# State space product behind the second third of the feed-forward, gate turned in the seventh block

## The chip, the cores and the metric

One core of a Trainium2 chip. The metric is device microseconds of one launch.

## The reference, cut to what matters

Batch 64, 128 heads (positions), width 1024. Three layers, all in float32:

```
h  = s4d_kernel(log_dt, x, B, ...)            # 128 heads: 2*Re(sum_n C*V), V = exp(dtA * l), l < 1024
h  = concat([cls_tok, h], axis=1)             # 129 rows of 1024 per batch item
h1 = h  + (y + D*u), y = u convolved with K (causal, along the width), u = layernorm(h)
h2 = h1 + base + lora:
     n = layernorm(h1)
     base = n @ W_base.T + b_base
     gate = sparsemax(n @ W_router.T + b_router)              # 8 experts
     lora = sum_e gate_e * (n @ lora_A[e]) @ lora_B[e]        # rank 16
```

In the kernel's names the tile after the state space layer is h1 and the tile after the convolution is h2.

## The kernel before, in words

The 128 heads are worked two at a time with the 64 batch items: a tile is 128 partitions (2 heads x 64) by 1024. Tile 0 is the class token, tiles 1 to 64 are the heads; `steps` (L297) runs steps 0 to 65 on every engine, most in a hardware loop of two steps, the first three and last five written out. In step t the kernel convolves tile t, and does the feed-forward of tile t-1 (`feed`) and the state space product of tile t+1 (`nxt`); `cur`, `feed`, `nxt`, `more` say which of these a step has. There is no planner: each engine has its own written order, and semaphores tie them.

Each float32 matrix product is three passes over halves: hi*hi, lo*hi, hi*lo (`three`, L455 to L459). ScalarE rounds a tile to its hi half, and VectorE or POOL subtracts for the lo half.

Order of TensorE in a step (L545 to L615): the triangle into both banks of p_a and the u product into the end of p_b (convolution of tile t; waits for h1hi and h1lo); the first third of the feed-forward (`feed_forward` with c = 0; waits for h2hi, h2lo, and `fin` of two tiles ago; it holds the low-rank and router columns); the state space product into all of p_b (`h1T`, waits for g_split, q_split, u_out); the second and the last third; the low-rank products (wait for `hw_split`, L605). A third is eight blocks (k) of three matmuls. Inside the last third, ahead of block 2, the gated low-rank row `hw` is transposed into the first 128 columns of p_b (L623 to L627, sem hwT); that waits for `gated` and for h1lo of the next tile, since h1_lo is read from the same columns.

ScalarE in a step (L753 to L812): turned h1 back into words (L762), g_hi (L712), x to PSUM (L707), u_y (L773), cut of h2 into halves (L777), copy of the state space product (L722) and its rounding (L717, sem h1hi), u_hi (L665), cut of h1 (`part_h1`, L726, sem h1cut), hw_hi (L793, waits hwT), waves (L660), turned h2 back (L807) and its rounding (L810, sem h2hi), q_hi (L702).

VectorE in a step (L1185 to L1272): statistics of h1, centre and residual, statistics of h2, `gate_step` (L1161 to L1170, sem gated), first finish, `low_h1` (L1183, sem h1lo), eight `phases` instructions (L1126 to L1136), hw_lo (L1266, waits hw_split), the two `products` (L1156, sem g_prod), three finishes (sem fin).

POOL in a step (L923 to L965): q_lo, rstd1, g_lo, q (make_q), turn_l, h2_bias, rstd2, u (L835) and u_lo, powers (L883 to L890, waits waves), `make_g` (L909, sums the two products, waits g_prod), h2_lo (L964, waits h2hi, sem h2lo). SyncE: x loads, transposing DMAs of h2 (waits h2cut) and h1 (waits h1cut), stores (wait fin).

Of the kernel before, what the change touches and what calls it, by code (L numbers as in the profile page):

```python
# [7 lines left out]
F32 = mybir.dt.float32  # L8
# [4 lines left out]
ACT = mybir.ActivationFunctionType  # L13
# [14 lines left out]
NC = len(CUTS) - 1  # L28
# [94 lines left out]
def build(nc, a, out, dbg=None):  # L123
    with ExitStack() as ctx:
# [58 lines left out]
        hw_hi, hw_lo = sb("hw_hi", [P, P], F32R), sb("hw_lo", [P, P], F32R)  # L183
# [20 lines left out]
        S = {n: sem(n) for n in names}  # L204
# [81 lines left out]
        u_psum, hw_psum = p_b[:, 6 * P:8 * P], p_b[:, 0:P]  # L286
# [36 lines left out]
        mul, add, sub = ALU.mult, ALU.add, ALU.subtract  # L323
# [163 lines left out]
        def _(pe):  # L487
# [57 lines left out]
            def step(t, par, turn):  # L545
                n = t if isinstance(t, int) else None
                cur, feed, nxt = n is None or n <= TILES, n is None or n >= 1, n is None or n < TILES
                prv = 1 - par
                if cur:
                    pe.wait_ge(S["h1hi"], t + 1)  # L550
                    pe.wait_ge(S["h1lo"], t + 1)
                    if feed:
                        pe.wait_ge(S["h2_s"], 2 * t)
                    if n == 1:
                        pe.wait_ge(S["h2_t"], 1)
                    triangle(pe, 0, True, True).then_inc(S["y_mm"], 1)
                    if n == 0:
                        turn_w(4)
                    if n == 1:
                        turn_w(7)  # L560

                    triangle(pe, 1, True, False)
                    if n == 0:
                        pe.wait_ge(S["t_sum_hi_s"], 1)
                        pe.wait_ge(S["t_sum_done"], 1)
                    for i in range(2):
                        for x, out_block, at in ((2 + i, 4, 1 - i), (i, 6, 3 - i)):
                            last = three(pe, p_a[:, out_block * P:(out_block + 2) * P], h1_hi[:, x, :], h1_lo[:, x, :],  # L570
                                         t_sum_hi[:, at * P:(at + 2) * P], t_sum_lo[:, at * P:(at + 2) * P],
                                         False, i == 1 and out_block == 6)
                    if n == 0:
                        turn_w(5)
                    pe.wait_ge(S["u_split"], t + 1)
                    for i in range(2):
                        last = three(pe, u_psum, u_hi[:, i * P:(i + 1) * P], u_lo[:, i * P:(i + 1) * P],
                                     t_hi[:, (4 - i) * P:(6 - i) * P], t_lo[:, (4 - i) * P:(6 - i) * P], i == 0, i == 1)
                    last.then_inc(S["y_mm"], 1)
                if n == 1:  # L580
                    pe.wait_ge(S["w_hi_s"], NB)
                    pe.wait_ge(S["w_lo_s"], NB)
                    pe.wait_ge(S["ar_done"], 1)
                if feed:
                    pe.wait_ge(S["h2hi"], t)
                    pe.wait_ge(S["h2lo"], t)
                    feed_forward(t, prv, 0, n)
                if nxt:
                    pe.wait_ge(S["u_out"], t + 1)
                    pe.wait_ge(S["g_split"], t + 1)  # L590
                    pe.wait_ge(S["q_split"], t + 1)
                    for h in range(TH):
                        g_of = [g[:, h, :, :].rearrange("p a c -> p (a c)") for g in (g_hi, g_lo)]
                        last = three(pe, p_b[:, h * 512:(h + 1) * 512], q_hi[:, h, :], q_lo[:, h, :], *g_of, True, True)
                    last.then_inc(S["h1T"], 1)
                if n == 0:
                    turn_w(6)
                    pe.wait_ge(S["h2_s"], 2)
                    for k in range(NB):
                        last = pe.transpose(p_a[:, k * P:(k + 1) * P], h2[:, k * P:(k + 1) * P], ident)  # L600
                    last.then_inc(S["h2_tr"], 1)
                if feed:
                    feed_forward(t, prv, 1, n)
                    feed_forward(t, prv, 2, n)
                    pe.wait_ge(S["hw_split"], 2 * t)  # L605
                    if n == 1:
                        pe.wait_ge(S["lb_done"], 1)
                    for c in range(NC):
                        bank, w = product(c)
                        at = c * 512 + (AR if c == 0 else 0)  # L610
                        o = slice(w.start - AR if c else 0, w.stop - AR)
                        if c == 0:
                            pe.wait_ge(S["base0"], t)
                        three(pe, p_f[:, at:bank.stop], hw_hi[:, :], hw_lo[:, :], lb_hi[:, o], lb_lo[:, o], c == 0, True)\
                            .then_inc(S["o_mm"], 1)  # L615

            def feed_forward(t, prv, c, n):

                if n is None or n >= 2:
                    pe.wait_ge(S["fin"], NC * (t - 2) + c + 1)  # L620
                bank, w = product(c)
                for k in range(NB):
                    if c == 2 and k == 2:  # L623
                        pe.wait_ge(S["gated"], t)
                        if n is None or n < TILES:
                            pe.wait_ge(S["h1lo"], t + 2)
                        pe.transpose(hw_psum, hw[:, :], ident).then_inc(S["hwT"], 1)  # L627
                    last = three(pe, p_f[:, bank], h2_hi[:, prv, k, :], h2_lo[:, prv, k, :], wa_hi[:, k, w], wa_lo[:, k, w],
                                 k == 0, c == 0 and k == NB - 1)
                if c == 0:  # L630
                    last.then_inc(S["ar_mm"], 1)
# [5 lines left out]
        def _(act):  # L637
# [24 lines left out]
            def high_u(t):  # L662

                act.wait_ge(S["u_done"], t + 1)
                act.activation(u_hi, u, ACT.Copy).then_inc(S["u_hi_s"], 1)  # L665
# [59 lines left out]
            def part_h1(t):  # L725
                act.activation(h1_halves[:, :, :], halves_of(flat_t(h1_t)), ACT.Copy).then_inc(S["h1cut"], 1)  # L726
# [26 lines left out]
            def step(t, par, turn):  # L753
                n = t if isinstance(t, int) else None
                cur, feed, nxt = n is None or n <= TILES, n is None or n >= 1, n is None or n < TILES
# [22 lines left out]
                if nxt:  # L778
                    take_h1(t + 1, p_b)
                    if n == 0:  # L780
                        act.wait_ge(S["h2_tr"], 1)
                        act.activation(flat_t(h2_t), p_a[:, :], ACT.Copy).then_inc(S["h2_t"], 1)
                    high_u(t + 1)
                    part_h1(t + 1)
                if n == 0:
                    high_w(6)
                    act.wait_ge(S["ar_cent"], 1)
                    act.activation(wa_hi[:, :, 0:AR], ar_raw, ACT.Copy).then_inc(S["ar_hi_s"], 1)
                if feed:
                    act.wait_ge(S["hwT"], t)  # L790
                    if n is None or n >= 2:
                        act.wait_ge(S["o_mm"], NC * (t - 1))
                    act.activation(hw_hi[:, :], hw_psum, ACT.Copy).then_inc(S["hw_split"], 1)  # L793
                if n == 2:
                    act.wait_ge(S["size_rest"], 2)
                    act.activation(spare, spare, ACT.Exp).then_inc(S["rest_done"], 1)
# [216 lines left out]
        def _(dve):  # L1013
# [45 lines left out]
            k, r, p, two = (t[:, 0:H] for t in (exp_k, exp_r, exp_p, exp_two))  # L1059
# [121 lines left out]
            def low_h1(t, bank):  # L1181
                dve.wait_ge(S["h1hi"], t + 1)
                dve.tensor_tensor(by_head(h1_lo), by_head_psum(bank), by_head(h1_hi).bitcast(F32), sub).then_inc(S["h1lo"], 1)  # L1183

            def step(t, par, turn):  # L1185
                n = t if isinstance(t, int) else None
# [58 lines left out]
                    finish(prv, 0, False).then_inc(S["base0"], 1)  # L1245
                if nxt:
                    low_h1(t + 1, p_b)
                if n == 0:
                    dve.scalar_tensor_tensor(out=ar_raw, in0=bcast(p_s[:, 256:256 + AR], 1, NB), scalar=-1.0 / L, in1=ar_raw,
                                             op0=mul, op1=add).then_inc(S["ar_cent"], 1)  # L1250
                    low_w(6)
                    dve.wait_ge(S["ar_hi_s"], 1)
                    dve.tensor_tensor(wa_lo[:, :, 0:AR], ar_raw, wa_hi[:, :, 0:AR].bitcast(F32), sub).then_inc(S["ar_done"], 1)
# [7 lines left out]
                                          mul).then_inc(S["size_rest"], 1)  # L1261
                if n is None or n < TILES - 2:
                    phases(t + 3)
                if feed:
                    dve.wait_ge(S["hw_split"], 2 * t - 1)
                    dve.tensor_tensor(hw_lo[:, :], hw_psum, hw_hi[:, :].bitcast(F32), sub).then_inc(S["hw_split"], 1)  # L1266
                if more:
                    products(t + 2, par)
                if feed:
# [43 lines left out]
```

## Time and profile before

| what | us |
|---|---|
| median of 2 runs | 1488.7 (1487.86 to 1489.54) |
| profiled execution, time | 1487.21 |
| profiled execution, span | 1485.4 |
| busy TensorE / VectorE / ScalarE / POOL | 1428.2 / 1199.8 / 985.4 / 1080.7 |

The span is what the profiler saw of the execution; 1.8 us lie around it. Busy time of TensorE includes the pipelined tails of its matmuls. Times in the timelines are counted from the start of the span; a line holds start, duration, engine, line of the kernel, operation, output and inputs, and in brackets idle time of the engine before it and what ended that.

### The profile page before, as it was taken

Reading aid. Unit: us, or ns where it says so; the run is one execution under the profiler, and the core shown is the slowest. Engines: PE = TensorE matmul, PEld = TensorE weight load, DVE = VectorE, ACT = ScalarE, POOL = GpSimd, SP = SyncE. Lnnn points to the kernel's source line nnn. Section 1 sums busy time; section 2 is a strip of 40 time slices with the busy share of each in tenths; the row PEclk is TensorE's granted clock in tenths of the full one; section 3 lists DMA queues with packets and bytes.
Section 4 is the critical chain, followed back from the end, with each engine's and each line's share of the span. In section 5 each row is a group of like instructions: output and inputs, shape, how many; then the busy total and the mean of one; then the engine's idle time right before and its main releaser. Section 6 shows DMA issues by size and latency. Waiting matters only on the chain.

```text
span 1485.4 us, 26117 instructions
## 1 busy us (share of the span) xinstructions
PE 1428.2 (96%) x8487; PEld 1379.4 (93%) x8487; DVE 1199.8 (81%) x2418; ACT 985.4 (66%) x960; POOL 1080.7 (73%) x1278
## 2 busy tenths in 40 slices
PE   3688999999999999999999999999999999999998
PEld 3488999999999999999999999999999999999997
DVE  8778888888888888888888888888888888888863
ACT  7466676676667666766666676667666766766661
POOL 6566777877877787778778777877787777778751
PEclk7789999999999999999999999999999999999999
DMA  6023333333333333333333333333333333333331
GB/s 218 21 54 64 79 75 76 79 90 75 78 78 88 78 78 78 79 77 79 86 74 78 78 88 78 78 78 82 78 80 81 74 78 78 88 77 78 71 86 43
DMA packets 288981, 117.90 MB, mean 79 GB/s; under 512 B 269945, under 2 KB 278658, under 8 KB 288962
## 3 DMA queue, kind: packets, MB, share of 16 engines
q1 hardware_dynamic: 288962, 117.67, 32.7%
q8 instruction: 10, 0.16, 0.1%
q14 instruction: 9, 0.07, 0.0%
HBM read 16.71 MB, written 33.82 MB: 34 GB/s over the span
## 4 chain that ended last, share of the span: by engine, by line
PE 90%; DVE 6%; ACT 1%; issue 1%; POOL 0%; DMA 0%; DVEq 0%; ACTq 0%; POOLq 0%
PE p_f L457 20%; PE p_f L458 20%; PE p_f L459 20%; PE p_a L457 6%; PE p_a L459 6%; PE p_a L458 6%; PE p_b L457 3%; PE p_b L459 3%; PE p_b L458 3%; PE p_a L474 2%; DVE h_halves L335 1%; PE p_b L627 1%; DVE top_sums L1164 0%; DVE st L1141 0%; DVE h_t L331 0%
## 5 line engine op out<-in xcount | busy, mean ns | idle before, releaser
L457 PE MATMUL p_f<-wa_hi,h_hi 128*128 128x386 f32 (+1 forms) x1560 | 537.0, 344 | 7.4 <-POOL h_lo L964 5.2
L458 PE MATMUL p_f<-wa_lo,h_hi 128*128 128x386 f32 (+1 forms) x1560 | 530.6, 340 | 0.0
L459 PE MATMUL p_f<-wa_hi,h_lo 128*128 128x386 f32 (+1 forms) x1560 | 530.0, 340 | 0.0
L1141 DVE BATCH_NORM_STATS2 st<-h 128x6 f32<-128x512 f32 x260 | 167.3, 685 | 181.1 <-ACT h L762 174.5
L457 PEld LDWEIGHTS p_f<-wa_hi,h_hi 128*128 128x128 f32 x1560 | 295.6, 190 | 11.0 <-issue 8.0
L458 PEld LDWEIGHTS p_f<-wa_lo,h_hi 128*128 128x128 f32 x1560 | 295.3, 189 | 3.0
L459 PEld LDWEIGHTS p_f<-wa_hi,h_lo 128*128 128x128 f32 x1560 | 294.1, 189 | 0.0
L777 ACT ACTIVATE h_t<-h 128x2048 uint16<-128x2048 uint16 x64 | 122.4, 1912 | 174.6 <-DVE h L1202 174.6
L909 POOL TENSOR_TENSOR g_a<-g_a,g_b 128x1024 f32<-128x1024 f32 x64 | 153.9, 2405 | 47.8 <-DVE g_b L1156 47.8
L883 POOL TENSOR_TENSOR power<-wave,size 128x128 f32<-128x128 f32 x64 | 29.5, 462 | 206.3 <-ACT wave L660 206.3
L964 POOL TENSOR_TENSOR h_lo<-h_t,h_hi 128x1024 fp32r<-128x1024 f32 x65 | 156.3, 2405 | 13.9 <-ACT h_hi L810 13.9
L948 POOL TENSOR_TENSOR h_bias<-h,biases 128x1024 f32<-128x1024 f32 x65 | 155.9, 2398 | 12.2 <-DVE h L1202 12.2
L807 ACT ACTIVATE h_t<-h_turned 128x2048 uint16<-128x2048 uint16 x64 | 162.9, 2545 | 0.3 <-DMA h_turned<-h_t 0.3
L762 ACT ACTIVATE h<-h_turned 128x2048 uint16<-128x2048 uint16 x64 | 162.7, 2542 | 0.0
L921 POOL TENSOR_TENSOR g_lo<-g_a,g_hi 128x1024 fp32r<-128x1024 f32 x64 | 153.6, 2400 | 0.5 <-ACT g_hi L712 0.5
L1164 DVE TENSOR_TENSOR top_sums<-biases,top 128x64 f32<-128x64 f32 x65 | 149.3, 2297 | 2.2
L457 PE MATMUL p_a<-t_hi,h_hi 128*128 128x512 f32 (+2 forms) x390 | 138.4, 355 | 1.6 <-DVE h_lo L1183 1.6
L458 PE MATMUL p_a<-t_lo,h_hi 128*128 128x512 f32 (+2 forms) x390 | 132.4, 340 | 0.0
L459 PE MATMUL p_a<-t_hi,h_lo 128*128 128x512 f32 (+2 forms) x390 | 132.4, 339 | 0.0
L726 ACT ACTIVATE h_halves<-h_t 128x2048 uint16<-128x2048 uint16 x64 | 121.3, 1896 | 0.0
L1178 DVE SCALAR_TENSOR_TENSOR res<-p_f,rstd,h_bias 128x250 f32<-128x250 f32 (+2 forms) x195 | 104.7, 565 | 0.2
L1196 DVE SCALAR_TENSOR_TENSOR p_a<-neg_cum,mv,p_a 128x512 f32<-128x512 f32 x130 | 92.2, 752 | 11.0 <-PE p_b L459 3.1
(217 smaller groups left out, 3139.2 us busy)
## 6 DMA issues: line engine op xcount, KB each, us to landing
out<-res SPq DMA_DIRECT2D x129, 256.0 KB, 3.0
x_in<-in_x SPq DMA_DIRECT2D x64, 128.0 KB, 2.1
early<-in_w_base SPq DMA_DIRECT2D x4, 512.0 KB, 9.7
h_bias<-in_w_base SPq DMA_DIRECT2D x2, 512.0 KB, 5.7
res<-in_w_base SPq DMA_DIRECT2D x2, 512.0 KB, 7.7
h_turned<-h_halves SPq DMA_TRANSPOSE x64, 3.7
h_turned<-h_t SPq DMA_TRANSPOSE x64, 3.7
biases<-in_biases SPq DMA_DIRECT2D x1, 552.0 KB, 11.9
```

The source lines that it names most:

```text
L457: pe.matmul(o, x_hi, y_hi, start=start, stop=False)
L458: pe.matmul(o, x_hi, y_lo, start=False, stop=False)
L459: return pe.matmul(o, x_lo, y_hi, start=False, stop=stop)
L762: act.activation(halves_of(h1[:, :]), h1_turned[:, :, :].rearrange("p (r k) c -> p r (k c)", r=2), ACT.Copy)\
L777: act.activation(h2_halves.rearrange("p (r l) -> p r l", r=2), halves_of(h2[:, :]), ACT.Copy).then_inc(S["h2cut"], 1)
L807: act.activation(halves_of(flat_t(h2_t)), h2_turned[:, :, :].rearrange("p (r k) c -> p r (k c)", r=2), ACT.Copy)\
L909: pool.tensor_tensor(flat(g_a), flat(g_a), flat(g_b), ALU.add).then_inc(S["g_done"], 1)
L921: pool.tensor_tensor(flat(g_lo), flat(g_a), flat(g_hi).bitcast(F32), ALU.subtract).then_inc(S["g_split"], 1)
L948: pool.tensor_tensor(h2_bias[:, par, :], h2[:, :], bias, ALU.add).then_inc(S["h2b"], 1)
L964: pool.tensor_tensor(h2_lo[:, par, :, :], h2_t[:, :, :], h2_hi[:, par, :, :].bitcast(F32), ALU.subtract)\
L1141: ins = dve.bn_stats(st[:, s, half, :], src[:, 512 * half:512 * half + 512])
L1164: then(dve.tensor_tensor(top_sums[:, :, :], sparse[:, 0:E * E].rearrange("p (k i) -> p k i", k=E), bcast(top[:, :], 1, E), mul))
```

## The change

TensorE does the second third ahead of the state space product, and transposes the gate ahead of block 6 (the seventh) of the last third instead of block 2. ScalarE rounds the transposed gate (hw_hi) ahead of `part_h1` instead of behind it. VectorE subtracts for hw_lo right behind `low_h1`, ahead of `phases`, instead of behind them. POOL and SyncE keep their order.

```diff
@@ TensorE, step @@
                     feed_forward(t, prv, 0, n)
+                if feed:
+                    feed_forward(t, prv, 1, n)
                 if nxt:
                     pe.wait_ge(S["u_out"], t + 1)
                     pe.wait_ge(S["g_split"], t + 1)
...
                 if feed:
-                    feed_forward(t, prv, 1, n)
                     feed_forward(t, prv, 2, n)
                     pe.wait_ge(S["hw_split"], 2 * t)
@@ TensorE, feed_forward @@
                 for k in range(NB):
-                    if c == 2 and k == 2:
+                    if c == 2 and k == 6:
                         pe.wait_ge(S["gated"], t)
@@ ScalarE, step @@
                     high_u(t + 1)
+                if feed:
+                    act.wait_ge(S["hwT"], t)
+                    if n is None or n >= 2:
+                        act.wait_ge(S["o_mm"], NC * (t - 1))
+                    act.activation(hw_hi[:, :], hw_psum, ACT.Copy).then_inc(S["hw_split"], 1)
+                if nxt:
                     part_h1(t + 1)
                 if n == 0:
                     high_w(6)
                     act.wait_ge(S["ar_cent"], 1)
                     act.activation(wa_hi[:, :, 0:AR], ar_raw, ACT.Copy).then_inc(S["ar_hi_s"], 1)
-                if feed:
-                    act.wait_ge(S["hwT"], t)
-                    if n is None or n >= 2:
-                        act.wait_ge(S["o_mm"], NC * (t - 1))
-                    act.activation(hw_hi[:, :], hw_psum, ACT.Copy).then_inc(S["hw_split"], 1)
@@ VectorE, step @@
                     low_h1(t + 1, p_b)
+                if feed:
+                    dve.wait_ge(S["hw_split"], 2 * t - 1)
+                    dve.tensor_tensor(hw_lo[:, :], hw_psum, hw_hi[:, :].bitcast(F32), sub).then_inc(S["hw_split"], 1)
...
                     phases(t + 3)
-                if feed:
-                    dve.wait_ge(S["hw_split"], 2 * t - 1)
-                    dve.tensor_tensor(hw_lo[:, :], hw_psum, hw_hi[:, :].bitcast(F32), sub).then_inc(S["hw_split"], 1)
```

## Rows read from the trace of the kernel before

**Rows 1.** The page: the chain that ended last, and an issue row of DMAs (median us to landing).

```profile
PE 90%; DVE 6%; ACT 1%; issue 1%; POOL 0%; DMA 0%; DVEq 0%; ACTq 0%; POOLq 0%
...
h_turned<-h_halves SPq DMA_TRANSPOSE x64, 3.7
```

**Rows 2.** Timeline of TensorE over one tile in the middle.

```profile
799.80 0.40 PE L457 MATMUL p_a<-t_hi,h_hi 128*128 128x512 f32 x1
...
805.54 0.34 PE L457 MATMUL p_f<-wa_hi,h_hi 128*128 128x386 f32 x1
...
809.79 0.39 PE L457 MATMUL p_b<-g_hi,q_hi 128*128 128x512 f32 x1
...
811.19 0.34 PE L457 MATMUL p_f<-wa_hi,h_hi 128*128 128x388 f32 x1
...
815.48 0.34 PE L457 MATMUL p_f<-wa_hi,h_hi 128*128 128x386 f32 x1
...
816.54 0.29 PE L627 MATMUL p_b<-ident,hw 128*128 128x128 f32 x1
...
819.87 0.28 PE L457 MATMUL p_f<-lb_hi,hw_hi 128*128 128x250 f32 x1
...
821.29 0.40 PE L457 MATMUL p_a<-t_hi,h_hi 128*128 128x512 f32 x1
```

**Rows 3.** Timeline of ScalarE over the same tile and into the next.

```profile
811.39 1.03 ACT L722 ACTIVATE h_t<-p_b 128x1024 f32<-128x1024 f32 x1 [0.62 <-PE p_b L459]
812.45 1.06 ACT L717 ACTIVATE h_hi<-h_t 128x1024 fp32r<-128x1024 f32 x1
...
814.93 1.90 ACT L726 ACTIVATE h_halves<-h_t 128x2048 uint16<-128x2048 uint16 x1
816.96 0.28 ACT L793 ACTIVATE hw_hi<-p_b 128x128 fp32r<-128x128 f32 x1
...
822.54 2.55 ACT L762 ACTIVATE h<-h_turned 128x2048 uint16<-128x2048 uint16 x1
```

**Rows 4.** Timeline of VectorE over the same tile.

```profile
815.23 1.22 DVE L1183 TENSOR_TENSOR h_lo<-p_b,h_hi 128x1024 fp32r<-128x1024 f32 x1
816.36 0.22 DVE L1126 TENSOR_TENSOR turn_f<-planes_t,powers 128x64 f32<-128x64 f32 x1
...
818.35 0.28 DVE L1266 TENSOR_TENSOR hw_lo<-p_b,hw_hi 128x128 fp32r<-128x128 f32 x1
818.55 1.21 DVE L1156 TENSOR_TENSOR g_a<-p_x,uw 128x1024 f32<-128x1024 f32 x1
```

**Rows 5.** Timeline of POOL at the end of that tile.

```profile
823.33 2.41 POOL L964 TENSOR_TENSOR h_lo<-h_t,h_hi 128x1024 fp32r<-128x1024 f32 x1
```

**Rows 6.** Timelines of the fourth tile: POOL, TensorE, VectorE, TensorE.

```profile
135.52 2.38 POOL L964 TENSOR_TENSOR h_lo<-h_t,h_hi 128x1024 fp32r<-128x1024 f32 x1
...
138.16 0.44 PE L457 MATMUL p_f<-wa_hi,h_hi 128*128 128x386 f32 x1 [1.63 <-POOL h_lo L964]
...
149.71 1.22 DVE L1183 TENSOR_TENSOR h_lo<-p_b,h_hi 128x1024 fp32r<-128x1024 f32 x1
...
150.98 0.33 PE L627 MATMUL p_b<-ident,hw 128*128 128x128 f32 x1 [0.93 <-DVE h_lo L1183]
```

**Rows 7.** Timelines near the end: TensorE, ScalarE, VectorE, TensorE.

```profile
1459.06 0.27 PE L627 MATMUL p_b<-ident,hw 128*128 128x128 f32 x1
...
1459.37 0.28 ACT L793 ACTIVATE hw_hi<-p_b 128x128 fp32r<-128x128 f32 x1 [4.88 <-PE p_b L627]
...
1459.68 0.29 DVE L1266 TENSOR_TENSOR hw_lo<-p_b,hw_hi 128x128 fp32r<-128x128 f32 x1 [2.93 <-ACT hw_hi L793]
...
1466.09 0.41 PE L457 MATMUL p_f<-wa_hi,h_hi 128*128 128x386 f32 x1 [2.16 <-issue]
```

**Rows 8.** Stretches: length, busy (instructions) of five engines, granted clock, DMA share, GB/s.

```profile
86.00:94.00 8.00, 4.93 (x19) 4.97 (x20) 6.50 (x12) 3.55 (x4) 7.84 (x9) 0.79 0.05 16
126.75:129.12 2.37, 0.00 (x1) 0.01 (x1) 2.13 (x11) 2.12 (x1) 0.00 (x0) 1.00 0.54 122
```

## The prediction

> **What bounds the kernel now.** I read the chain that ended last first: it is TensorE for 90% of the span and nothing else counts [rows 1]. Then the timeline of TensorE over one tile in the middle: the triangle starts at 799.80, the next one at 821.29, so a tile costs 21.49 us, and between the two every matmul starts when the one before it has streamed [rows 2]. Sixty tiles of this kind are nearly the whole span. So moving matmuls about can't shorten a tile; the change can only take away short stalls of the first tiles, or make stalls where there are none. The question is how much slack the other engines have. I read that from their timelines over the same tile.
>
> Two waits stand close to TensorE. The first third of the feed-forward needs the low half of the turned h2. POOL writes it; the write that starts at 823.33 ends at 825.74 [rows 5]. The third that needs it starts 21.49 after 805.54, at 827.03 [rows 2]. Slack: 1.29 us. The other is the turning of the gate (the transpose into the first columns of p_b), which must wait until VectorE has read those columns for h1_lo: that read begins at 815.23 and is over, at 1.22 us [rows 6], at 816.45; the transpose starts at 816.54 [rows 2, 4]. VectorE then does the eight phase instructions from 816.36 [rows 4], the two products, and POOL adds them and, only after that, writes the low half of h2. That is one in-order line from "p_b was read" to "feed-forward may start". I call its start Tr (the start of the transpose) and its end F (the start of the next first third).
>
> **The change part by part.** *The state space product goes behind the second third.* It now starts at 809.79, and the second third takes 815.48 - 811.19 = 4.29 us [rows 2], so the product and all that follows from it is 4.29 us later. TensorE's own work is the same.
>
> *The gate is turned in the seventh block instead of the third.* Eight blocks are some 4.3 us, so four blocks are about 2.1 us. That gives VectorE time, but less than the 4.29 us that the product lost.
>
> From F to Tr in the new order, step by step: first third 809.79 - 805.54 = 4.25; second third 4.29; product's start to ScalarE's copy of it 811.39 - 809.79 = 1.60; to the rounding 1.06; the rounding itself 1.06 [rows 2, 3]; hand-over to VectorE some 0.03; h1_lo 1.22, and the transpose 0.05 behind its end, as in the fourth tile, where it did wait (149.71 + 1.22, then 150.98) [rows 6]. Sum 13.56. A first third that had to wait also starts slower, since its weights come after the wait (0.44 us for a matmul that else takes 0.34) [rows 2, 6]: 0.08 more. Total 13.64.
> Without that wait, TensorE would reach the seventh block 4.33 + 4.29 + 1.40 + 3.19 = 13.21 after F (six blocks at 0.53). So it waits 0.43 there.
>
> *ScalarE rounds the gate ahead of cutting h1, VectorE subtracts it ahead of the phases.* Both were behind other work. Now ScalarE stands idle until the transpose is through, and VectorE until ScalarE is, and behind them on their queues stand the cut of h1, the wave and the turned h2, and the phases, products and finishes. From Tr on: transpose to ScalarE 0.31 (1459.06 to 1459.37) or 0.42 (816.54 to 816.96); ScalarE to VectorE's subtraction 1459.68 - 1459.37 = 0.31; the next instruction of VectorE 0.20 later (818.35 to 818.55) [rows 2 to 4, 7]. So the phases begin 0.93 after Tr, where before they began 0.18 ahead of it. From the phases' start to the end of POOL's write it was 825.74 - 816.36 = 9.38; the subtraction no longer stands between, less 0.20: 9.18. From that end to TensorE 0.26 (135.52 + 2.38 to 138.16 in the fourth tile) [rows 4 to 6]. Tr to F: 0.93 + 9.18 + 0.26 = 10.37 (10.26 with the shorter step).
>
> TensorE by itself needs from Tr to F: transpose and two blocks 1.24, the low-rank products 821.29 - 819.87 = 1.42, the next tile's convolution 805.54 - 799.80 = 5.74 [rows 2], together 8.40. It will wait 10.37 - 8.40 = 1.97 us. The tile becomes 13.64 + 10.37 = 24.01 us, 2.52 more than 21.49: 1.97 at the feed-forward, 0.43 at the transpose, and restarts.
>
> Does anything hide it? POOL's line could be shorter only if its sum of the products stood behind the write of h2; it doesn't. Does anything make it worse? The low-rank product needs the gate's low half 0.31 + 0.31 + 0.29, some 0.9 to 1.0, after Tr; the last two blocks take 1.2: covered, by 0.2. ScalarE's cut of h1 (1.90) ends some 2.5 after Tr, ahead of the wave, which the phases hold until 3.0; with SyncE's transposing DMA (3.7 to landing [rows 1]) h1 is there at 6.3, and ScalarE wants it 6.18 behind the phases' start (822.54 - 816.36) [rows 3, 4], at 7.1. The stores are issued behind the last finish, at about 6.9, so they don't meet that DMA; SyncE's queue is otherwise as before. VectorE could do h1_lo no sooner than its row of gate work lets it: 815.23 - (822.54 - 21.49) = 14.18 behind ScalarE's copy of h1, that is 21.3 behind Tr [rows 3, 4]; the rounded h1 comes 12.34 behind F, at 22.7. With 1.4 us of slack this is the next limit, and not reached. The finishes of a tile end at Tr + 6.9, ahead of F.
>
> *How often.* Phases are made in steps 1 to 61, so 61 x 2.52 = 153.7 us. Step 62 has products but no phases (8 instructions, 2.1 us), which leaves the wait at the transpose, 0.5; step 63 both in small, 0.9. In step 64 the transpose is 2.1 later, ScalarE takes the turned h2 only behind it, and TensorE already waits there: the last first third starts at 1466.09 after 2.16 of idling [rows 7]: 2.1. In the first tiles TensorE already waits (1.63 in the fourth [rows 6]), so the new stalls partly stand on old ones and partly last in full, as the change also lets the third tile's subtraction pass the long size work: -4 to +5, taken as 0. Sum 153.7 + 0.5 + 0.9 + 2.1 = 157.2. On the profiled execution, 1487.2 us (span 1485.4 and 1.8 around it), that is 1644.4; the median of the runs is 1.5 above it. Predicted 1646.
>
> **The rivals.** *Clock.* Each tile will hold an idle stretch of 2.0 us. For: from 86 to 94, where TensorE worked only 4.93 of 8 us and its idle time lay in one piece with a few matmuls in it, the mean granted clock was 0.79, a mix of the levels 1.2 and 2.4 GHz [rows 8]. Against: in the idle 126.75 to 129.12 the clock stayed 1.00 [rows 8], and 2.16 idle near the end left the next matmul at 0.41 us [rows 7]. Were it to fall in each tile as it did there, the clock lost is 0.21 x 8 = 1.7 us of full speed, and the way from F to Tr takes it in full: 61 x 1.7 = 104, 1750 us. [...] The row at 126.75 speaks for the other reading.
>
> *Not slower.* POOL's write of h2 keeps its place in time, and all that the change moves is slack. It decides at 1.29 us: if the phases start less than that later against TensorE than now, no stall comes and the time is 1489, perhaps 2 less, as the third tile's subtraction passes the size work. For: three of the four edits only reorder work that has slack of its own. Against: even if the transpose didn't have to wait, four blocks of 0.53 put it at 816.54 + 2.13 = 818.67, and the phases 0.93 behind it, at 819.60, 3.24 later than the 816.36 of now; that would have to be off by two and a half times.
>
> *Only the transpose waits.* If POOL were to finish the products' sum ahead of time, only 0.43 stays at 63 transposes: 27 us, 1516. For it the rows give no instruction that could be skipped.
>
> **How the numbers follow.** Forecast 0.82; clock 0.08; only the transpose 0.04; not slower 0.03; the rest 0.03 for a wait that I have overlooked and that adds. The forecast's own range is set by hand-overs (0.1 each, six of them: 0.6 x 61 = 37 us either way at worst) and the first tiles: 1609 to 1683. It holds the time 8 in 10, so it is the range. A measurement of this kernel tells 2%, 30 us, from no change: slower by more 0.94, within 2% 0.05, faster 0.01.
>
> **What would show it.** Right: tiles 24.0 us apart; TensorE idle about 1.9 ahead of the first third, released by POOL's write of h2, and 0.4 ahead of the transpose, released by VectorE's h1_lo; the gate's rounding and subtraction each waiting on the engine before; VectorE idle ahead of the subtraction; granted clock 1.00. Wrong: no stall at the first third (then POOL's line has slack that I missed), a stall at the low-rank product (the 0.2 cover is gone), a stall at the transpose over 1 us (VectorE's gate work is the limit), or a clock under 1.00 in the middle.

## The result, and the profile after

The changed kernel takes 1652.97 us (median of 2 runs, 1652.63 to 1653.3) against 1488.7: ratio 1.1106, 95% interval 1.108 to 1.1133. Forecast was 1646 in 1609 to 1683. The profiled execution has a span of 1650.8 us, 165.4 more than before; the working expected 157.2.

The page of the changed kernel, busy times and the chain that ended last (before: [rows 1]):

```profile
PE 1462.5 (89%) x8487; PEld 1386.1 (84%) x8487; DVE 1180.2 (71%) x2418; ACT 972.2 (59%) x960; POOL 1083.3 (66%) x1278
...
PE 45%; DVE 19%; POOL 15%; ACT 10%; issue 10%; DVEq 1%; POOLq 0%; DMA 0%; ACTq 0%
```

TensorE fell from 96% busy to 89%, and the chain that was TensorE for 90% is now TensorE for 45%, VectorE, POOL and ScalarE for 44% together, and 10% "issue": the end is set by a ring that passes through all four engines.

The timelines of one tile in the middle, TensorE first (before: [rows 2]):

```profile
819.64 0.44 PE L457 MATMUL p_f<-wa_hi,h_hi 128*128 128x386 f32 x1 [1.84 <-POOL h_lo L966]
...
828.23 0.39 PE L457 MATMUL p_b<-g_hi,q_hi 128*128 128x512 f32 x1
...
833.26 0.33 PE L628 MATMUL p_b<-ident,hw 128*128 128x128 f32 x1 [0.30 <-DVE h_lo L1185]
...
843.64 0.44 PE L457 MATMUL p_f<-wa_hi,h_hi 128*128 128x386 f32 x1 [1.84 <-POOL h_lo L966]
```

From the first third (F) to the next one it is 843.64 - 819.64 = 24.00 us. From F to the transpose (Tr) it is 13.62, from there to the next F 10.38. The forecast had 24.01, 13.64 and 10.37. The brackets name the two stalls: 1.84 ahead of the first third for POOL's write of h2, 0.30 ahead of the transpose for h1_lo (the forecast said 1.97 and 0.43; the waits are some 0.15 longer than the brackets say, as the tail of the matmul before each one is booked as busy: 0.28 us, where such matmuls follow each other at 0.12).

ScalarE, VectorE and POOL in the same tile (before: [rows 3 to 5]):

```profile
829.82 1.03 ACT L723 ACTIVATE h_t<-p_b 128x1024 f32<-128x1024 f32 x1 [3.76 <-PE p_b L459]
830.88 1.07 ACT L718 ACTIVATE h_hi<-h_t 128x1024 fp32r<-128x1024 f32 x1
...
833.71 0.28 ACT L789 ACTIVATE hw_hi<-p_b 128x128 fp32r<-128x128 f32 x1 [1.46 <-PE p_b L628]
833.88 1.90 ACT L727 ACTIVATE h_halves<-h_t 128x2048 uint16<-128x2048 uint16 x1
836.32 0.31 ACT L661 ACTIVATE wave<-angle 128x128 f32<-128x128 f32 x1 [0.54 <-DVE angle L1138]
...
840.38 2.53 ACT L763 ACTIVATE h<-h_turned 128x2048 uint16<-128x2048 uint16 x1
```

```profile
831.98 1.23 DVE L1185 TENSOR_TENSOR h_lo<-p_b,h_hi 128x1024 fp32r<-128x1024 f32 x1 [1.86 <-ACT h_hi L718]
834.02 0.29 DVE L1252 TENSOR_TENSOR hw_lo<-p_b,hw_hi 128x128 fp32r<-128x128 f32 x1 [0.81 <-ACT hw_hi L789]
834.23 0.21 DVE L1128 TENSOR_TENSOR turn_f<-planes_t,powers 128x64 f32<-128x64 f32 x1
...
836.21 1.22 DVE L1158 TENSOR_TENSOR g_a<-p_x,uw 128x1024 f32<-128x1024 f32 x1
```

```profile
838.63 2.42 POOL L911 TENSOR_TENSOR g_a<-g_a,g_b 128x1024 f32<-128x1024 f32 x1 [0.40 <-DVE g_b L1158]
841.00 2.40 POOL L966 TENSOR_TENSOR h_lo<-h_t,h_hi 128x1024 fp32r<-128x1024 f32 x1
```

Read them as one line. ScalarE copies the product at 829.82, 1.59 behind its start, rounds it at 830.88, and VectorE has waited 1.86 for that when it starts h1_lo at 831.98. The transpose follows at 833.26; ScalarE waited 1.46 for it and rounds the gate at 833.71 (0.45 behind it; 0.42 forecast); VectorE waited 0.81 for that and subtracts at 834.02; only then come the phases, at 834.23, 0.97 behind the transpose (0.93 forecast). The wave is at 836.32, POOL's sum at 838.63, its write of h2 at 841.00, which ends at 843.40, and TensorE starts 0.24 later.

The same in sums, from the view of who waited for whom over 1000 us in the middle of the changed kernel (total us, times, longest):

```profile
DVE h_lo L1185 <- ACT h_hi L718: 80.9, 42, 3.5
...
PE p_f L457 <- POOL h_lo L966: 74.6, 41, 1.8
ACT hw_hi L789 <- PE p_b L628: 61.2, 42, 1.5
DVE hw_lo L1252 <- ACT hw_hi L789: 34.1, 42, 0.8
...
PE p_b L628 <- DVE h_lo L1185: 12.5, 42, 0.3
```

Each of the five hand-overs of the ring shows 41 or 42 times in these 1000 us of some 42 tiles. TensorE's wait of 1.8 is most of the loss of 2.5 us in a tile; the 0.3 at the transpose and slower restarts are the rest. The waits of ScalarE and VectorE say why POOL was late.

The tile is right to 0.01, so where are the other 8 us? Three tiles of the middle are 25.55 us instead of 24.00, and in them TensorE's waits are no longer than elsewhere. The stretches of one of them (length, busy of TensorE, its weight loads, VectorE, ScalarE and POOL, then granted clock, DMA share, GB/s):

```profile
1467.00:1469.11 2.11, 0.28 (x4) 0.09 (x2) 0.70 (x2) 2.11 (x2) 2.11 (x2) 1.00 0.84 221
1469.11:1471.00 1.89, 1.89 (x10) 1.89 (x11) 1.72 (x4) 0.74 (x3) 1.27 (x4) 0.91 0.05 14
1471.00:1473.00 2.00, 2.00 (x8) 2.00 (x7) 1.97 (x5) 0.00 (x0) 2.00 (x1) 0.50 0.15 53
1473.00:1475.00 2.00, 2.00 (x11) 2.00 (x10) 1.88 (x3) 1.37 (x1) 1.92 (x4) 0.73 0.00 0
1475.00:1477.00 2.00, 2.00 (x13) 2.00 (x12) 1.92 (x4) 0.54 (x1) 2.00 (x3) 1.00 0.05 12
```

After the idle piece that ended at 1469.11 the granted clock fell to 0.50, the lower level, and came back within 1473 to 1475 with TensorE busy all the while. The first third and what follows it to the product's start took 10.13 us (1469.11 to 1479.24) instead of the 8.59 of the tile above. It happened three times: 3 x 1.56 = 4.7 us. The size work of the third step made one wait of 7.42 us there, and the clock was low behind it for longer:

```profile
143.84:146.00 2.16, 2.16 (x7) 2.16 (x8) 1.99 (x4) 1.38 (x3) 0.88 (x3) 0.50 0.00 0
...
136.50:143.84 7.34, 0.00 (x0) 0.01 (x1) 1.88 (x5) 7.30 (x7) 6.03 (x7) 0.70 0.27 71
```

Here the way from F to the product's start was 11.23 instead of 8.59, 2.6 us more. And near the end an idle piece of 3.88 us stood ahead of the last first third, from which the last transpose is 14.22 us away where the rows of before, with four blocks added, give 11.81: 2.4 more, and from 1629.10 to 1633.00 the granted clock was 0.50. Together I put 9.7 us down to the clock; it is an estimate, as the first tiles of the kernel before also hold stretches at the lower level. Without them the excess is 155.7 us, and the forecast sum was 157.2.

### The profile page after: what moved, and what is told of

Its sections match the earlier page's. It is cut to its first block, busy times and chain, and to the rows that moved or that the text cites. A ratio compares the mean times of both kernels' runs of the same rounds, so it can differ in the third digit from the quotient of the medians.

```text
span 1650.8 us, 26117 instructions
## 1 busy us (share of the span) xinstructions
PE 1462.5 (89%) x8487; PEld 1386.1 (84%) x8487; DVE 1180.2 (71%) x2418; ACT 972.2 (59%) x960; POOL 1083.3 (66%) x1278
## 3 DMA queue, kind: packets, MB, share of 16 engines
HBM read 16.71 MB, written 33.82 MB: 31 GB/s over the span
## 4 chain that ended last, share of the span: by engine, by line
PE 45%; DVE 19%; POOL 15%; ACT 10%; issue 10%; DVEq 1%; POOLq 0%; DMA 0%; ACTq 0%
PE p_f L457 13%; PE p_f L458 12%; PE p_f L459 12%; POOL h_lo L966 9%; POOL g_a L911 6%; DVE h_lo L1185 5%; DVE g_b L1158 4%; ACT h_hi L718 4%; ACT h_t L723 4%; PE p_b L459 2%; PE p_b L458 2%; PE p_b L457 2%; PE p_b L628 1%; ACT hw_hi L789 1%; DVE turn_f L1129 1%
## 5 line engine op out<-in xcount | busy, mean ns | idle before, releaser
L457 PE MATMUL p_f<-wa_hi,h_hi 128*128 128x386 f32 (+1 forms) x1560 | 544.8, 349 | 122.5 <-POOL h_lo L966 113.8
L457 PEld LDWEIGHTS p_f<-wa_hi,h_hi 128*128 128x128 f32 x1560 | 301.2, 193 | 138.0 <-issue 135.3
L723 ACT ACTIVATE h_t<-p_b 128x1024 f32<-128x1024 f32 x64 | 65.9, 1029 | 245.5 <-PE p_b L459 245.5
L1185 DVE TENSOR_TENSOR h_lo<-p_b,h_hi 128x1024 fp32r<-128x1024 f32 x64 | 78.3, 1224 | 125.3 <-ACT h_hi L718 125.3
L837 POOL TENSOR_TENSOR q_b<-h_t 128x256 f32<-128x256 f32 x65 | 48.9, 752 | 122.0 <-ACT h_t L723 121.5
```

Of the source, the lines that this page charges most:

```text
L457: pe.matmul(o, x_hi, y_hi, start=start, stop=False)
```

## The experiments

All were timed with runs of the kernel before beside them on the same chip (1487.2, 1487.1 and 1486.9 us in the three groups). "Tile" is the usual distance between two transposes in the middle, where the normal ones lie within 0.05 us of each other; the number of long ones is from the 56 distances of the middle.

### One part of the change at a time

**The orders of ScalarE and VectorE alone** (product and transpose as before):

```text
ScalarE: hw_hi ahead of part_h1
VectorE: hw_lo behind low_h1, ahead of phases
```

> Only the new order on ScalarE and VectorE; product and transpose where they were. My prediction's reading: the phases start 1.1 us later, under the 1.29 us of slack at the first third, so no change: 1489. Second theory, read from the trace afterwards: phases, wave, turned h2, turned h1, statistics, gate step and h1_lo follow each other on ScalarE, VectorE and POOL without any slack in 21.47 us, so this second ring has none to give; the phases 1.1 later make it 22.1 to 22.6, with TensorE waiting 0.6 to 1.1 at the transpose: 1525 to 1556.

1556.2 us, ratio 1.0463 (1.0445 to 1.048), tile 22.57 us. TensorE's waits in the middle 1000 us:

```profile
PE p_b L627 <- DVE h_lo L1184: 39.2, 44, 0.9
```

0.9 us ahead of each transpose, none at the first third. My slack of 1.29 us says no change, so that reading fell. The second ring was named beforehand, read from the trace once the changed kernel's result was known, with a tile of 22.1 to 22.6. From the rows its length is: phases 0.93 behind the transpose, ScalarE's turned h1 6.18 behind the phases, h1_lo 14.18 behind that [rows 3, 4], 1.22 long and 0.05 to the transpose, 22.56. It came out at 22.57, so none of these stretches could shrink.

In the kernel before, the distances 6.18 + 14.18 + 1.13 add up to 21.49, but that proves nothing, since the starts around any closed ring add up to one tile. What tells is that no step in it starts later than its input:

```profile
818.21 0.23 DVE L1136 SCALAR_TENSOR_TENSOR angle<-angle,turn_k 128x64 f32<-128x64 f32 x1
...
818.47 0.31 ACT L660 ACTIVATE wave<-angle 128x128 f32<-128x128 f32 x1 [1.23 <-DVE angle L1136]
...
825.12 1.29 DVE L1141 BATCH_NORM_STATS2 st<-h 128x6 f32<-128x512 f32 x2 [2.78 <-ACT h L762]
```

The last phase instruction ends at 818.44 and ScalarE makes the wave at 818.47. It then works without a pause to the turned h1, which ends at 825.09, and VectorE takes the statistics of it at 825.12 and works without a pause to the next h1_lo and the phases. The kernel before had two limits of the same length, TensorE and this ring, and TensorE being busy throughout had hidden the second. Of this ring 2.2 us are VectorE waiting for POOL inside the gate work (last section).

**The transpose in the seventh block alone:**

```diff
-                    if c == 2 and k == 2:
+                    if c == 2 and k == 6:
```

> Only the transpose moved to the seventh block. Slack theory: ScalarE's wave is 0.7 us later behind the rounding of the gate, the products 0.8 later behind the subtraction, under the 1.29 us of slack at the first third; the transpose is 2.1 later, so h1_lo has 1.4 to spare: no stall, 1489 within 0.3%, tile 21.45. Rival (any later transpose is paid): tile over 22, 1520 or more.

1496.6 us, ratio 1.0062 (1.0046 to 1.0079): 0.6% slower, tile 21.58, where 21.46 is the usual one of the kernel before. The expectation of 1489 missed by a little. No wait shows, but TensorE's weight loads (first fence) and POOL's write of h2 (second) in one tile show the 0.1 us:

```profile
829.02 0.19 PEld L459 LDWEIGHTS p_b<-t_hi,t_lo 128*128 128x128 f32 x1
829.25 0.19 PEld L457 LDWEIGHTS p_f<-wa_hi,h_hi 128*128 128x128 f32 x1
```

```profile
826.60 2.40 POOL L964 TENSOR_TENSOR h_lo<-h_t,h_hi 128x1024 fp32r<-128x1024 f32 x1
```

The weights of the first third are loaded at 829.25, 0.25 behind the end of POOL's write (829.00). In the kernel before each load was some 0.12 ahead of its matmul; here it comes after the wait, and the matmuls behind it fall some 0.1 behind. The slack of 1.29 is about 1.05 when the hand-over of 0.24 to 0.26 is counted. The products start 7.44 ahead of the third (821.82) where they started 8.48 ahead of it in the kernel before, so they and POOL's write are 1.04 later and have used it up.

**The product behind the second third alone:**

```diff
+                if feed:
+                    feed_forward(t, prv, 1, n)
                 if nxt:
...
-                    feed_forward(t, prv, 1, n)
```

> Only the product behind the second third; gate still turned in the third block, ScalarE and VectorE in their old order. Ring theory: h1_lo ends 13.5 us after the first third starts, TensorE is at the third block 11.0 after it, so it waits about 2.5 us at the transpose and nowhere else; POOL's write of h2 comes 22.8 after the start of the first third, TensorE needs it only at 24.0. Tile 24.0 to 24.1 us, 63 tiles, about 1650. Rival (the new order on ScalarE and VectorE is the whole cause): tile 21.5, 1489. Rival (any late product gives the same stall at the feed-forward): 1.8 us of waiting at the first third.

1702.5 us, ratio 1.1448 (1.1425 to 1.1471): slower than the whole change. Tile 24.04 as expected, and all the waiting at the transpose:

```profile
PE p_b L628 <- DVE h_lo L1184: 95.3, 40, 2.4
```

2.4 us, 40 times, and no line for the first third. The expected 1650 missed by 52, and the reason is the clock: 32 of 56 tiles are 25.52 on the mean, which is 47 us, and the mean granted clock is 0.952.

**Product and transpose together, both orders old:**

```text
product behind the second third; k == 6
ScalarE and VectorE as before
```

> Product behind the second third and gate turned in the seventh block, ScalarE and VectorE in their old order. Ring theory: the phases follow h1_lo at once, 13.5 us after the start of the first third, and POOL's write ends 9.4 later, so the next first third can start at 23.1 to 23.2; the tile is 23.15 us: 0.43 at the transpose, about 1 us at the low-rank product (VectorE subtracts behind the phases), next to nothing at the first third. 1594 us, 59 faster than the changed kernel, though it lacks two of its reorderings. Rival (the reorderings on ScalarE and VectorE are needed to keep the low-rank product from waiting longer than they cost): slower than 1653.

1592.8 us, ratio 1.071 (1.0688 to 1.0731), tile 23.12, no long tiles. TensorE's waits in the middle:

```profile
PE p_f L457 <- DVE hw_lo L1267: 34.5, 43, 0.8
PE p_b L628 <- DVE h_lo L1184: 12.7, 43, 0.3
```

0.8 at the low-rank product for the gate's low half, 0.3 at the transpose, none at the first third. So the new orders removed a wait of 0.8 us and made one of 1.84 in its place: taking the two reorderings out of the changed kernel gives back 60 us.

**Everything but the product's move:**

```text
feed_forward(t, prv, 1, n) back behind the state space product; k == 6 and both new orders kept
```

> Product back in its old place; gate turned in the seventh block, ScalarE and VectorE in the new order. Ring theory: the transpose is 13.2 us behind the start of the first third whatever the product does, since TensorE itself is there no sooner, and POOL's write ends 10.4 after it: tile 23.6 us, all the loss (2.0) at the first third, none at the transpose; 61 tiles, about 1618. Rival (the late product is the cause): 1489, no stall.

1640.2 us, ratio 1.1028 (1.1006 to 1.105), tile 23.55, and only one kind of wait:

```profile
PE p_f L457 <- POOL h_lo L965: 76.5, 42, 1.9
```

1.8 us ahead of each first third (76.5 over 42 tiles). The product's move is worth only 0.45 us of the tile once the rest of the change is there. 12 of the 56 tiles are 25.08 long, which is most of what lies between 1640 and the expected 1618.

**The whole change, with VectorE's order put back:**

```text
hw_lo back behind phases(t + 3); hw_hi still ahead of part_h1
```

> The changed kernel with VectorE's order put back (subtraction for the gate behind the phases), ScalarE in the new order. Ring theory: only VectorE's wait delays the phases, so this is like the version with both old orders: tile 23.2, about 1 us waited at the low-rank product, 1594 to 1597. Rival (ScalarE's idling ahead of the cut of h1 is what counts): stays near 1653.

1594.3 us, ratio 1.0719 (1.0697 to 1.074), tile 23.11. With VectorE's order as before, ScalarE's new order makes no difference (23.11 against 23.12), and putting VectorE's back into the changed kernel gains 59 us. VectorE's new order with ScalarE's old one was not run.

### POOL's place in the ring

```diff
 pool_h2_first: make_g (sum of the products) behind the write of h2_lo
 pool_twice:
+                    own(pool.tensor_tensor(h2_lo[...], h2_t[...], h2_hi[...], ALU.subtract))
+                    own.wait()
```

> The changed kernel with POOL writing the low half of h2 ahead of summing the products. Ring theory: the write then waits for ScalarE's rounding of h2, 6.9 us after the transpose, and ends at 9.4 instead of 10.1: tile 23.2 to 23.4, 1605 to 1615. Rival (POOL is not on the path, the last thing late is ScalarE's rounding of h2): no change, 1653.

1599.3 us, ratio 1.0752 (1.073 to 1.0773), tile 23.24, wait ahead of the first third 1.1 instead of 1.84. The tile is in the expected 23.2 to 23.4; the time is some 6 us below the expected 1605 to 1615, of which 4.7 are the three long tiles that are gone. POOL's order is on the path.

> The changed kernel with POOL's write of the low half of h2 done twice, 2.4 us more on POOL. Ring theory: each is paid in full, tile 26.4, 1653 + 61 x 2.4 = 1800, with TensorE idle 4.3 us ahead of each first third. Clock theory on top: an idle piece of 4.3 us lets the clock fall each time (it fell after 7.42 and after some of the 1.84 us pieces), 1.5 to 2.6 us more per tile: 1890 to 1960 and mean granted clock clearly under 1. Rival (POOL has slack): 1653.

1915.5 us, ratio 1.2878 (1.2852 to 1.2903), mean granted clock 0.915:

```profile
PE p_f L457 <- POOL h_lo L968: 148.4, 35, 4.3
```

The idle piece is 4.3 us, as worked out. All 56 tiles of the middle are long, 27.67 at least and 28.19 on the mean, where the ring alone gives 26.4: the clock fell in each of them and cost about 1.8 more.

### Is it the clock?

The same 12 matmuls of 256 columns were put ahead of TensorE's wait for h2 in the changed kernel and in the version without the product's move; their result is not used.

```diff
+                if cur and feed:
+                    for _ in range(12):
+                        pe.matmul(p_b[:, 0:256], t_hi[:, 0:P], t_hi[:, 0:2 * P], start=True, stop=True)
                 if feed:
                     pe.wait_ge(S["h2hi"], t)
```

> The changed kernel with 12 matmuls of 256 columns (about 1.4 us, result unused, into the free columns of p_b) ahead of TensorE's wait for h2, so that it idles 0.4 there instead of 1.84. Clock theory: the tiles of 25.55 us are those in which the clock fell after the idle piece; with less idling they are gone, tiles stay at 24.0, the fall after the single 7.4 us wait in the third step and the one near the end may stay: 1653 - 4.7 = 1648. Rival (the long tiles come from something else, a DMA or instruction fetch): three tiles of 25.5 remain, 1653; or the extra matmuls delay the first third: over 1653.

> The same 12 unused matmuls in the version with the product in its old place, which waits 1.9 us ahead of the first third and had 15 to 16 tiles of 25.1 us among those of 23.55 (1640 us). Clock theory: the long tiles are gone, 1640 - 15.5 x 1.53 = 1616, which is also what the ring alone gave for it (1618). Rival (something else makes long tiles): 1640.

The changed kernel with them: 1652.0 us, tile 24.03, no long tile. The other: 1624.8 us instead of 1640.2, tile 23.58, no long tile where there had been 12. The wait in the first:

```profile
PE p_f L457 <- POOL h_lo L969: 17.6, 42, 0.5
```

0.4 us instead of 1.84. So the long tiles do come from TensorE's idling, since giving it something to do there removed every one in both kernels. In time the first pair is no proof: 1652.0 against 1653.0 is no more than runs of one kernel differ, and the expected 1648 was missed, since the extra matmuls lengthen each of 61 tiles by 0.03 and two of the last ones, which hardly wait, by 1.2 each (23.40 and 21.52 instead of 22.24 and 20.31). The second pair shows 15 us of the 18 that 12 tiles of 25.08 instead of 23.55 are worth (1616 was expected).

### The size work where two engines wait

The size work of step 2 costs the kernel before one tile of 27.73 us. I moved it to where VectorE and ScalarE wait in that step.

```text
VectorE, step 2: the two size instructions to the start of the step, ahead of stats(h1)
ScalarE, step 2: Exp of the sizes behind u_y, ahead of the cut of h2
```

> The kernel before with the size work of step 2 (3.95 us on VectorE, table load and Exp on ScalarE) moved to where the two engines wait: VectorE at the start of the step, ScalarE behind u_y. The third tile then costs 22 to 23 us instead of 27.73, and the second ring has no slack to lose a second time: 1487 - 4 to 5 = about 1483, 0.3% faster than the kernel before. Rival (work put into ScalarE's gap delays the cut of h2 and with it the tile as much as it frees): 1487.

1486.1 us against 1486.9, ratio 0.9988 (0.9979 to 0.9997): 0.8 us faster, where the runs of the kernel before lie between 1486.3 and 1488.9, so hardly more than the same, and not the 4 to 5 us expected. The third tile came down to 21.46, and the second went up from 21.56 to 26.13. VectorE's and POOL's rows say why:

```profile
106.65 7.15 DVE L1209 TENSOR_TENSOR size<-planes_t,powers 128x1792 f32<-128x1792 f32 x2
```

```profile
107.74 4.18 POOL L964 TENSOR_TENSOR h_lo<-h_t,h_hi 128x1024 fp32r<-128x1024 f32 x1
```

The two instructions took 7.15 us; at their old place they took 3.95. There POOL stood idle; here it was summing and writing h2, and its write took 4.18 instead of 2.41. So VectorE's statistics of h1 came late (113.72, though ScalarE had h1 ready at 109.47) and so did the first third. ScalarE's part was not what delayed the tile: its cut of h2 waited 1.80 us for VectorE. In this execution the last tile was also 1.5 us longer (18.22 instead of 16.71): the clock was 0.55 from 1464 to 1466 and 0.59 from there to 1468. The last wait had ended at 1463.55 and was 2.14 long, where the 2.16 of before [rows 7] left the clock whole.

## Why the prediction was right, and where it missed

**The tile.** From F to Tr and from Tr to F, each as a sum of rows, came out within 0.02 of the measured. Inside them misses of up to 0.04 cancel (the phases were 0.97 behind the transpose instead of 0.93, TensorE 0.24 behind POOL instead of 0.26). Because the terms were taken from both a middle tile and the fourth tile, where TensorE did wait, the hand-overs and restarts had prices too. The places and causes of the two stalls were as forecast, and pool_h2_first and pool_twice show that POOL's line is part of the ring, not merely the last name in a row.

**Which edit costs.** The prediction put the ring together from all edits and didn't say what each is worth. The parts aren't additive: alone, the product gives a tile of 24.04, the orders 22.57, the transpose 21.58; together 24.00; without VectorE's order 23.12; without the product 23.55. That is what several rings give, of which the longest counts.

**The clock, a term sized at nothing.** The forecast took the clock as whole, and named a clock under 1.00 in the middle as a sign of being wrong; the rival took it as falling in each tile, 104 us. It fell in three of the middle tiles and at the two long waits, 9.7 us, which covers the miss between 1646 and 1653. That it stayed so small is luck: nothing in the prediction tells three falls from the 32 of the product alone. The row at 126.75 [rows 8], from which I took that a stall of this length leaves the clock alone, was one case; the runs, with 56 such waits each, show that it is a matter of how often, and that two kernels with the same 1.8 us can differ by four times in it. The Trainium skill, "TensorE: Matmul & The Clock Gate", section "HAM oscillation", describes a matmul kernel in which a wait of some 3 to 5 us for a DMA behind each burst of matmuls brings the half clock back every time. pool_twice, with its 4.3 us, agrees in all its tiles; the changed kernel's waits of 1.8 us are shorter than those of that kernel and still brought it back, in three of 56. The price of a fall was about right: the rival's 1.7 us against 1.56. Its rows from 86 to 94 had been a poor guide to how often, as the idle piece there was 3.57 us long.

**"Not slower", where the step failed.** This rival's point of decision, 1.29 us of slack for the phases, was wrong: orders_only moves the phases by 1.11 and the time rises by 4.6%. What the runs showed in its place is the second ring without any slack. The prediction had its pieces and used them only as a check of the new order ("VectorE could do h1_lo no sooner than ..."), with the length of the old tile put in for the missing piece, without asking whether any of its steps had waited longer than for its input in the kernel before. For the changed kernel the check held: there VectorE waited 1.86 for the rounded h1, where 1.4 was worked out.

**First and last tiles.** Taken as 0 and 2.1. Without the clock the whole excess is 1.5 below the sum, which leaves them inside the -4 to +5. The steps 62 and 63 came out at 0.8 and 0.3 where 0.5 and 0.9 were worked out.

## What to carry to other kernels

An engine that is busy for the whole tile doesn't prove that it is the only limit: follow each closed ring of waits from row to row and see whether every step in it starts as soon as its input is there. The distances always add up to the tile; a ring without a gap in it is a second limit. Before moving a short hand-over (here a 0.3 us rounding and subtraction) ahead of long independent work on an in-order engine, ask what the instruction must wait for; if its input comes late, everything behind it comes late, and a wait of 0.8 on the consumer can be the cheaper one. When a change makes a stall, one stall in the old trace doesn't say how often the clock will fall behind it; here the same 1.8 us did it in 3 tiles or in 12.

## What the runs showed of the hardware

**A short wait of TensorE lowers the clock in some tiles and not in others, and in more of them the longer it is.** Length of the idle piece in each tile, and falls to the lower level among 56 middle tiles: 0.8 and 0.3 us (p_k6), 0.9 (orders_only), 1.1 (pool_h2_first): none; 1.8 in the changed kernel: 3; 1.8 without the product's move: 12; 2.4 (product alone): 32; 4.3 (POOL's write twice): all. Between the two kernels of 1.8 us, 3 and 12 falls at the same length, the runs don't say what decides. A fall cost 1.5 to 1.6 us where the piece was 1.8 to 2.4 long, 1.8 in the tiles of 4.3, and by the estimates above 2.4 at 3.9 and 2.6 at 7.4.

**A VectorE instruction with two SBUF operands and POOL wait for each other.** The size instructions: 3.95 us with POOL idle, 7.15 with POOL at work, whose write of h2 took 4.18 instead of 2.41. The Trainium skill, "SBUF — State Buffer", section "SBUF: two separate sides", says that such an instruction and a POOL instruction that reads SBUF hold a port pair in turn, each for its whole length; this case's numbers agree. The same stands in the second ring of the kernel before, in every tile of the middle. The last two of these rows are one instruction, beside POOL's and with POOL idle:

```profile
810.70 2.40 POOL L948 TENSOR_TENSOR h_bias<-h,biases 128x1024 f32<-128x1024 f32 x1
...
810.79 2.39 DVE L1164 TENSOR_TENSOR top_sums<-biases,top 128x64 f32<-128x64 f32 x1
...
1471.09 0.23 DVE L1164 TENSOR_TENSOR top_sums<-biases,top 128x64 f32<-128x64 f32 x1
```

The gate's sums take 2.39 us beside POOL's instruction and 0.23 without it. No run here takes these 2.2 us out of the ring: in pool_h2_first, where the sums start ahead of POOL's instruction, they take 0.34, and the next instruction with two such operands takes 2.01 instead of 0.17.
